# Order of three kinds of TensorE work in one step of a fused attention and expert layer

## The chip, the cores and the metric

One core of one Trainium2 chip runs the whole kernel. The metric is device time in microseconds (us) of one execution; lower is better.

## What is computed

The layer adds causal attention with low-rank keys, values and queries and rotary positions, and a mixture of eight experts (two per token) with a shared one, to its input of 16 sequences of 256 tokens with 128 channels. Cut to what matters here:

```python
x = L0_attn_x                                     # (16, 256, 128)
xn = _layernorm(x)
# attention: 16 heads, 8 + 32 elements each
q = concat([q_content, rope(q_rope)]); k = concat([k_content, rope(k_rope)])
scores = einsum('bhqd,bhkd->bhqk', q, k) * scale  # causal mask: -inf above the diagonal
out = einsum('bhqk,bhkd->bhqd', softmax(scores), v) @ W_o
# experts: top 2 of 8 by softmax(xn @ Wg), each silu(xn @ W1 + b1) @ W2 + b2, and a shared expert
x = x + out + experts(xn)
```

## The kernel before

The five engines each run one hand-written program, and counters (semaphores) join them. The attention part is a loop over beats `t` from 0 to 71 with four steps `s` from 0 to 3 in each; every engine walks the same `for t, s in beats()` and issues what falls due. A group is four heads of one sequence; there are 64 groups (`NG`), four to a sequence, and each moves through the beats as through a pipeline: projected at its beat, rotated, split into high and low parts, turned, scored, and multiplied with the values some seven beats later.

In a step TensorE (PE in the profile) issues up to three pieces of work of the same size every time, each for one head or one part of another group:

- `head_scores` (lines 1721 to 1732) makes one head's transposed scores, with the maxima already in them as two more rows of the queries: two products and a mask product (L1728, L1729, L1731). They go to one of two banks of PSUM, `ST_PS`, and ScalarE (ACT) reads them in `exponential` (L976). The piece waits until the exponential of two heads before is done, and for the first head of a group until the rows of maxima have landed by DMA.
- `scores_for_max` (lines 1695 to 1710) makes the scores of a head of a group that is two beats younger, only to find the largest of each row: L1706, L1707, L1709. VectorE (DVE) reads them in `head_max` (L1248).
- `turn_parted` (lines 1683 to 1693) transposes a quarter of a still younger group: four transposes on L1691. ACT copies the result in `put_stack` (L982) into the tile `QK`, from which the other two read.

Behind these come, in the steps where they are due, the products with the values (L1742, L1745), the turning of a pair's result (`turn_pair`, L1753, after ACT's copy `heads_out` on L1062), the projection of the next group (L1670 to L1679), the turning of a group's maxima (`turn_maxima`, L1718) and, once in four beats, the first small products of a new sequence (L1773 to L1807). The chain of the maxima runs from `head_max` to DVE's L1259, `turn_maxima`, ACT's `put_max` (L990), DVE's `low_max` (L1266), and a DMA into `QK`.

`scores_for_max`, `turn_parted`, `turn_maxima` and two rarer pieces share three banks of PSUM in a ring, `B_PS`. The function `units_at` numbers these units in the order in which they are issued, and `bank_free(k)` lets unit `k` start only when unit `k - 3` has been read. `head_scores` is no unit of the ring. Which reader a unit waits for follows from the numbers, and it changes from beat to beat, since some steps have three units.

ACT's order in a step is written out by hand: a copy of a turned result (`oT`) or `put_max` where due, then `exponential`, then in step 3 once in four beats the copies of the new sequence's stacks (L946, L951, L937, L931), in step 0 `part_heads` (L1009, the longest), then `put_stack`, then the reading of the values (L1000) or of a pair's result (L1062). DVE's order is: `rotate` (L1233) in step 1, `low_max`, `head_max`, `negative_max`, `rotate_turned` (L1240, L1241), and then the work of the router and of the next layer norm. GpSimd (POOL) adds the turned half, takes the low parts (L794) and scatters rows for the experts (L851).

After the attention part, from about 462 us on, the experts run block by block on the same engines.

Of the kernel before, what the change touches and what calls it, by code (L numbers as in the profile page):

```python
# [45 lines left out]
MAX_AT, NEG_AT, SC_AT = 14, 18, 22  # L46
# [11 lines left out]
def group(g):  # L58

    return 0 <= g < NG  # L60
# [8 lines left out]
def head_of(g, n):  # L69

    return 8 * (g % PER // 2) + 2 * n + g % 2


def staged(t, s, at):

    g, n = divmod(STEPS * t + s - at, HG)
    return (g, n) if group(g) else (None, n)
# [80 lines left out]
def bank_of(k):  # L158

    return k % B_BANKS  # L160


def freed(k):

    return k // B_BANKS + 1
# [78 lines left out]
def build(nc, x, W_kv, g_kv, W_kdec, W_vdec, W_q, W_qdec, W_krope, W_qrope, W_o,  # L244
# [8 lines left out]
    with ExitStack() as ctx:  # L253
# [267 lines left out]
        def pair_at(t):  # L521

            return (t - 6) // 2 if group(t - 6) and (t - 6) % 2 else None
# [28 lines left out]
        def beats():  # L552

            return [(t, s) for t in range(FIRST, LAST + 1) for s in range(STEPS)]
# [1077 lines left out]
        def _(pe):  # L1632
# [3 lines left out]
            def bank_free(k):  # L1636

                if k >= B_BANKS:
                    pe.wait_ge(s_bfree[bank_of(k)], freed(k - B_BANKS))
# [43 lines left out]
            def turn_parted(g, i):  # L1683

                k = UNIT_NO[g, ("t", i)]
                if i == 0:
                    pe.wait_ge(s_lo, g + 1)
                odd, j = divmod(i, NT)
                bank_free(k)
                for n in range(HG):  # L1690
                    ins = nc.tensor.transpose(B_PS[bank_of(k)][0:KQ, n * P:(n + 1) * P].bitcast(F32R),  # L1691
                                              parted(g)[:, j * PH + 2 * n + odd, :], identr[:, :])
                ins.then_inc(s_bfill, 1)

            def scores_for_max(g, n):

                k, par, h = UNIT_NO[g, ("m", n)], g // PER % 2, head_of(g, n)
                ps = B_PS[bank_of(k)]
                q, kk = QK[0:KQ, par, 0, h, :], QK[0:KQ, par, 1, h, :]
                if n == 0:  # L1700
                    for side in range(2):
                        for j in range(NT):
                            i = UNIT_NO[g // 2 * 2 + side, ("t", g % 2 * NT + j)]
                            pe.wait_ge(s_bfree[bank_of(i)], freed(i))
                bank_free(k)
                mm(ps[:, 0:T], q[:, P:T], kk, start=True, stop=False, skip_group_check=True)  # L1706
                mm(ps[:, T:3 * P], q[:, 0:P], kk[:, 0:P], start=False, stop=False, skip_group_check=True)  # L1707
                diag = ps[:, P:3 * P].rearrange("p (a c) -> p a c", a=2)
                mm(diag, identb[:, :], mask_qk[:, :].unsqueeze(1).to_broadcast([P, 2, P]), start=False, stop=True,  # L1709
                   skip_group_check=True).then_inc(s_bfill, 1)  # L1710
# [10 lines left out]
            def head_scores(g, n):  # L1721

                ps, m, par, h = ST_PS[n % 2], HG * g + n, g // PER % 2, head_of(g, n)
                q, k = QK[0:KK, par, 0, h, :], QK[0:KK, par, 1, h, :]
                if n == 0:
                    pe.wait_ge(s_mrow[g % 2], 32 * (g // 2 + 1))
                at_least(pe, s_exp, m - 1)
                mm(ps[:, P:3 * P], k[:, 0:P], q, start=True, stop=False, skip_group_check=True)  # L1728
                mm(ps[:, 0:P], k[:, P:T], q[:, P:T], start=False, stop=False, skip_group_check=True)  # L1729
                diag = ps[:, 0:2 * P].rearrange("p (a c) -> p a c", a=2)  # L1730
                mm(diag, mask_qk[:, :], identb[:, :].unsqueeze(1).to_broadcast([P, 2, P]), start=False, stop=True,  # L1731
                   skip_group_check=True).then_inc(s_st, 1)
# [43 lines left out]
            def turn_rows(b, t=-1):  # L1776

                pe.wait_ge(s_xn, NT * (b + 1))
                at_least(pe, s_turned, t + 1)
                for j in range(NT):  # L1780
                    ins = nc.tensor.transpose(ROWS_PS[b][:, j * P:(j + 1) * P], xn[:, b * NT + j, :], ident[:, :])
                ins.then_inc(s_afill if b >= 3 else s_rfill, 1)

            def small_rows(b, t=-1):

                if b == 0:
                    pe.wait_ge(s_wsplit, 1)
                pe.wait_ge(s_xl, b + 1)
                at_least(pe, s_turned, t + 1)
                for j in range(NT):  # L1790
                    for a in range(2):
                        ins = mm(SMALL_PS[b][:, j * T:(j + 1) * T], xhl[b % X_SLOTS][:, a, j * P:(j + 1) * P], wsm[:, :],
                                 start=(a == 0), stop=(a == 1))
                ins.then_inc(s_afill if b >= 2 else s_sfill, 1)
# [9 lines left out]
            def turn_key_stacks(b):  # L1804

                for j in range(NT):
                    ins = nc.tensor.transpose(KS_PS[b][0:3 * RKV, (NT + j) * P:(NT + j + 1) * P].bitcast(F32R),  # L1807
                                              ks[:, j, :, :].rearrange("p a r -> p (a r)"), identr[:, :])
                ins.then_inc(s_afill if b >= 2 else s_kfill, 1)

            def turn_stacks(b, t=-1):

                pe.wait_ge(s_small, 2 * (b + 1))
                at_least(pe, s_turned, t + 1)
                turn_query_stacks(b)
                turn_key_stacks(b)
# [54 lines left out]
            for t, s in beats():  # L1871
                if (t, s) == (0, 2):
                    pe.wait_ge(s_small, 2)
                    turn_key_stacks(0)
                    small_rows(1)
                if (t, s) == (1, 2):
                    pe.wait_ge(s_wb, 16 * 4)
                    nc.tensor.transpose(BIAS_PS[:, 0:NE * FC + NE], braw, ident[0:NE * FC + NE, 0:NE * FC + NE])\
                        .then_inc(s_biasT, 1)
                if (t, s) == (3, 1):  # L1880
                    turn_stacks(1)
                if (t, s) == (3, 2):
                    pe.wait_ge(s_mask, 4)
                    pe.wait_ge(c_a, SMALL_STEPS + 2)
                    turn_rows(2)
                if (t, s) == (5, 2):
                    pe.wait_ge(s_ones, 16 * 2)
                    pe.wait_ge(s_bias, 2)
                g, n = staged(t, s, SC_AT)
                if g is not None:  # L1890
                    head_scores(g, n)
                g, n = staged(t, s, MAX_AT)
                if g is not None:
                    scores_for_max(g, n)
                lag, i = TURN_AT[s]
                if group(t - lag):
                    turn_parted(t - lag, i)
                if (t, s) == (LAST - 3, 1):
                    hidden(0, (1,))
                if values_at(t, s) is not None:  # L1900
                    group_values(values_at(t, s))
                if s == 0 and pair_at(t - 1) is not None:
                    turn_pair(pair_at(t - 1))
                if s == 0 and group(t):
                    project(t)
                g = begun(t, s, NEG_AT)
                if g is not None:
                    turn_maxima(g)
                if s == 1 and out_batch(t) in range(B - 1):
                    turn_normed(out_batch(t))  # L1910
                if s == 2:
                    if batch_at(t, -2) is not None:
                        turn_stacks(batch_at(t, -2), t)
                    if batch_at(t, -4) is not None:
                        small_rows(batch_at(t, -4), t)
                    if rows_at(t) is not None:
                        turn_rows(rows_at(t), t)
                    if group_at(t, POS_AT) is not None:
                        count_places(group_at(t, POS_AT), t)
                if s == 3 and out_batch(t) in range(B - 1):  # L1920
                    output_projection(out_batch(t))
                if (t, s) == (LAST - 3, 0):
                    pe.wait_ge(s_turned, NG)
                    pe.wait_ge(s_v, NG)
                    hidden(0, (0,))
                if (t, s) == (LAST - 2, 1):
                    ring_empty(pe)
                    hidden(0, (2,))
                if (t, s) == (LAST - 2, 2):
                    hidden(0, (3,))  # L1930
# [84 lines left out]
```

## Time and profile before

| | us |
|---|---|
| median of three runs | 688.34 |
| the three runs | 686.59 to 688.4 |
| the profiled execution, its own time | 686.96 |
| its span from the first to the last instruction | 685.2 |
| TensorE busy in the span | 640.0 (93%) |
| TensorE's weight loads busy | 550.1 (80%) |
| VectorE busy, ScalarE busy, GpSimd busy | 527.4, 527.2, 425.4 |

A line of the profile names the line of the kernel, the engine, the operation and the tiles written and read; `bank` stands for every bank of PSUM that isn't one of the first two. In square brackets stands how long the engine had stood idle before the instruction and what ended that. Matmuls are pipelined and their ends are modelled, so for TensorE the distance between starts is what is read.

### The profile page before, as it was taken

To read this page: it belongs to the slowest core of one execution; us is meant where nothing else is said; L and a number is where in the kernel's file an instruction comes from. 1 tells how busy PE (TensorE), PEld (TensorE's weight loads), DVE (VectorE), ACT (ScalarE), POOL (GpSimd) and SP (SyncE) were. 2 spreads that over 40 slices of the span, in tenths; PEclk is the share of its full clock that TensorE was granted. 3 is DMA by queue.
4 is the path that set the end of the run, shared out by engine and by line. 5 is a ranking of instruction groups with operands and counts; after the bars stand their busy time and mean duration, and the time that the engine had idled before them with its cause. 6 is when DMAs were issued, how large, how long until landed. Compare 5 with 4: busy or idle time off the path is not lost.

```text
span 685.2 us, 16441 instructions
## 1 busy us (share of the span) xinstructions
PE 640.0 (93%) x5478; PEld 550.1 (80%) x5478; DVE 527.4 (77%) x1338; ACT 527.2 (77%) x1070; POOL 425.4 (62%) x435
## 2 busy tenths in 40 slices
PE   4789999899999999999999999987999999999994
PEld 3778888788888888888888888875788888888883
DVE  7677787777778876768777788765879977788895
ACT  3678888888888888888788888873877777777772
POOL 4878776797887888878787675850000001755783
PEclk9999999999999999999999999998999999999998
DMA  6303213032132130202120100334458777888653
GB/s 174 114 3 109 72 41 111 27 100 87 38 122 67 58 117 10 93 30 64 61 68 14 35 13 19 95 123 152 156 193 247 238 245 240 299 274 275 212 148 88
DMA packets 51969, 79.37 MB, mean 116 GB/s; under 512 B 6305, under 2 KB 31886, under 8 KB 51886
## 3 DMA queue, kind: packets, MB, share of 16 engines
q1 hardware_dynamic: 47358, 69.82, 31.8%
q0 software_dynamic: 4096, 8.40, 4.4%
q8 instruction: 45, 0.74, 0.5%
q14 instruction: 38, 0.31, 0.1%
q10 hardware_dynamic: 432, 0.10, 0.1%
HBM read 47.82 MB, written 29.88 MB: 113 GB/s over the span
## 4 chain that ended last, share of the span: by engine, by line
PE 62%; DVE 12%; POOL 11%; ACT 6%; issue 6%; DMA 1%; POOLq 0%; DVEq 0%; ACTq 0%; SPq 0%
PE bank L1691 7%; PE bank L1952 7%; PE projections L1861 5%; PE bank L1861 5%; PE bank L1742 4%; PE bank L1728 4%; PE bank L1956 3%; POOL QK L903 3%; PE bank L1731 3%; PE bank L1706 3%; PE bank L1709 3%; PE projections L1675 2%; DVE mx L1248 2%; POOL heads_parted L794 2%; ACT QK L982 2%
## 5 line engine op out<-in xcount | busy, mean ns | idle before, releaser
L982 ACT ACTIVATE QK<-bank 120x512 fp32r<-120x512 f32 x256 | 155.0, 607 | 21.3 <-PE bank L1691 15.8
L976 ACT ACTIVATE prob<-bank 128x384 f32<-128x384 f32 x256 | 128.0, 501 | 52.9 <-PE bank L1731 52.9
L903 POOL DMA_INDIRECT QK<-expert_outs,out_at x64 | 67.4, 1053 | 149.4 <-DMA expert_outs<-prob 130.8
L1248 DVE TENSOR_REDUCE mx<-bank 128x3 f32<-128x384 f32 x256 | 140.9, 551 | 21.0 <-PE bank L1709 19.7
L1691 PE MATMUL bank<-identr,heads_parted 128*120 128x128 f32 x1024 | 135.6, 257 | 9.1 <-POOL heads_parted L794 5.4
L794 POOL TENSOR_TENSOR heads_parted<-rot,heads_parted 128x640 fp32r<-128x640 f32 x64 | 99.9, 1561 | 35.3 <-ACT heads_parted L1009 34.9
L1691 PEld LDWEIGHTS bank<-identr,heads_parted 128*120 128x120 f32 x1024 | 104.6, 139 | 15.8 <-POOL heads_parted L794 6.3
L1586 DVE TENSOR_TENSOR QK<-vaug,QK 128x512 fp32r<-128x512 f32 x124 | 86.1, 697 | 28.8 <-ACT QK L1100 25.7
L789 POOL TENSOR_TENSOR rot<-rot,t 128x512 f32<-128x512 f32 x64 | 82.2, 1284 | 24.2 <-DVE t L1241 24.0
L1706 PE MATMUL bank<-QK 120*128 120x256 f32 x256 | 93.1, 364 | 3.2 <-DVE mx L1248 2.3
L1728 PE MATMUL bank<-QK 122*128 122x256 f32 x256 | 89.5, 350 | 3.2 <-DMA QK<-mT 3.0
L1009 ACT ACTIVATE heads_parted<-rot 128x1280 fp32r<-128x1280 f32 x64 | 82.3, 1286 | 2.1 <-POOL rot L789 2.0
L851 POOL DMA_INDIRECT expert_rows<-xn,place_of x64 | 65.0, 1016 | 21.4 <-issue 10.9
L1233 DVE TENSOR_TENSOR rot<-projections,rope_table 128x640 f32<-128x640 f32 x64 | 52.5, 821 | 32.6 <-PE projections L1679 30.7
L1731 PE MATMUL bank<-identb,mask_qk 128*128 128x256 bf16 x256 | 73.3, 286 | 0.0
L1709 PE MATMUL bank<-mask_qk,identb 128*128 128x256 bf16 x256 | 73.0, 285 | 0.0
L1729 PE MATMUL bank<-QK 122*128 122x128 f32 x256 | 57.1, 223 | 0.0
L1707 PE MATMUL bank<-QK 120*128 120x128 f32 x256 | 57.0, 223 | 0.0
L1706 PEld LDWEIGHTS bank<-QK 120*128 120x128 f32 x256 | 51.5, 201 | 5.1 <-ACT QK L982 3.4
L1728 PEld LDWEIGHTS bank<-QK 122*128 122x128 f32 x256 | 48.8, 191 | 5.2 <-DMA QK<-mT 3.1
L1266 DVE TENSOR_TENSOR mT<-bank,mT 4x256 fp32r<-4x256 f32 x64 | 26.4, 412 | 30.2 <-ACT mT L990 29.8
L1707 PEld LDWEIGHTS bank<-QK 120*128 120x128 f32 x256 | 49.4, 193 | 0.0
(253 smaller groups left out, 1579.9 us busy)
## 6 DMA issues: line engine op xcount, KB each, us to landing
wb<-weight_parts SPq DMA_DIRECT2D x46, 512.0 KB, 4.8
weight_parts<-wb SPq DMA_DIRECT2D x18, 512.0 KB, 3.3
rot<-expert_rows SPq DMA_DIRECT2D x23, 256.0 KB, 4.3
expert_outs<-prob SPq DMA_DIRECT2D x23, 256.0 KB, 4.9
xn<-in_L_ffn_W SPq DMA_DIRECT2D x16, 256.0 KB, 3.8
xn_parts<-wb SPq DMA_DIRECT2D x16, 256.0 KB, 2.8
heads_parted<-xn_parts SPq DMA_DIRECT2D x8, 512.0 KB, 5.0
expert_rows<-zeros SPq DMA_DIRECT2D x15, 256.0 KB
```

The lines of the kernel that those rows point to most:

```text
L794: nc.gpsimd.tensor_tensor(low_of(g), rotated(g), high_of(g)[:, :, 0:D], ALU.subtract).then_inc(s_lo, 1)
L903: nc.gpsimd.indirect_dma_start(out=gy[:, t, k, :], out_offset=None, in_=outs_d[0:READY[q] * SLOTS, :], in_offset=bass.IndirectOffsetOnAxis ...
L976: act_f(prob[:, g % 2 * HG + n, :], ST_PS[n % 2][:, 0:3 * P], ACT.Exp, scale=SCALE).then_inc(s_exp, 1)
L982: act_f(stacked(g, i), B_PS[bank_of(k)][0:KQ, :].rearrange("p (h t) -> p h t", h=HG), ACT.Copy)\
L1248: V.tensor_reduce(mx[:, g % 2, 0:3, n], B_PS[bank_of(k)][:, 0:3 * P].rearrange("p (a c) -> p a c", a=3), AX.X, ALU.max, negate=True).then_ ...
L1586: V.tensor_tensor(aparts[:, m % 2, 1, c, :], act[c], high, ALU.subtract).then_inc(s_alo, 1)
L1691: ins = nc.tensor.transpose(B_PS[bank_of(k)][0:KQ, n * P:(n + 1) * P].bitcast(F32R), parted(g)[:, j * PH + 2 * n + odd, :], identr[:, :])
L1706: mm(ps[:, 0:T], q[:, P:T], kk, start=True, stop=False, skip_group_check=True)
L1707: mm(ps[:, T:3 * P], q[:, 0:P], kk[:, 0:P], start=False, stop=False, skip_group_check=True)
L1709: mm(diag, identb[:, :], mask_qk[:, :].unsqueeze(1).to_broadcast([P, 2, P]), start=False, stop=True, skip_group_check=True).then_inc(s_bfi ...
L1728: mm(ps[:, P:3 * P], k[:, 0:P], q, start=True, stop=False, skip_group_check=True)
L1731: mm(diag, mask_qk[:, :], identb[:, :].unsqueeze(1).to_broadcast([P, 2, P]), start=False, stop=True, skip_group_check=True).then_inc(s_st, 1)
```

## The change

In each step of TensorE's program `scores_for_max` is issued ahead of `head_scores` instead of behind it; `turn_parted` stays the third. Nothing else is changed: no instruction is added or removed, the units of the ring keep their numbers, and the other engines keep their orders.

```diff
                 if (t, s) == (5, 2):
                     pe.wait_ge(s_ones, 16 * 2)
                     pe.wait_ge(s_bias, 2)
+                g, n = staged(t, s, MAX_AT)
+                if g is not None:
+                    scores_for_max(g, n)
                 g, n = staged(t, s, SC_AT)
                 if g is not None:
                     head_scores(g, n)
-                g, n = staged(t, s, MAX_AT)
-                if g is not None:
-                    scores_for_max(g, n)
                 lag, i = TURN_AT[s]
                 if group(t - lag):
                     turn_parted(t - lag, i)
```

## Rows read from the trace of the kernel before

**Rows 1.** Busy time of each engine in the attention part (36 to 462 us).

```profile
core 0: us, PE busy (x) PEld busy (x) DVE busy (x) ACT busy (x) POOL busy (x), PEclk, DMA share, GB/s
36.00:462.00 426.00, 406.61 (x4273) 359.41 (x4270) 325.07 (x917) 355.27 (x775) 333.08 (x327) 1.00 0.20 63
```

**Rows 2.** Waits from 36 to 462 us: total us, times, longest us.

```profile
ACT prob L976 <- PE bank L1731: 43.5, 60, 1.3
ACT QK L982 <- PE bank L1691: 10.9, 18, 1.5
PEld bank L1691 <- ACT QK L982: 4.0, 12, 0.4
PE bank L1706 <- DVE mx L1248: 2.3, 7, 0.5
PE bank L1691 <- DVE mx L1248: 1.4, 3, 0.5
```

**Rows 3.** Timeline of TensorE: neighbours, at 36 and 458 us.

```profile
35.70 0.52 PE L1691 MATMUL bank<-identr,heads_parted 128*120 128x128 f32 x4
36.06 0.35 PE L1706 MATMUL bank<-QK 120*128 120x256 f32 x1
...
457.69 0.28 PE L1709 MATMUL bank<-mask_qk,identb 128*128 128x256 bf16 x1
457.73 0.36 PE L1728 MATMUL bank<-QK 122*128 122x256 f32 x1
```

**Rows 4.** Timeline of TensorE and ACT around a new sequence's stacks.

```profile
243.14 0.36 PE L1728 MATMUL bank<-QK 122*128 122x256 f32 x1
...
243.44 0.36 PE L1706 MATMUL bank<-QK 120*128 120x256 f32 x1
...
243.72 0.49 ACT L976 ACTIVATE prob<-bank 128x384 f32<-128x384 f32 x1 [0.41 <-PE bank L1731]
243.75 0.53 PE L1691 MATMUL bank<-identr,heads_parted 128*120 128x128 f32 x4
...
244.90 0.61 ACT L982 ACTIVATE QK<-bank 120x512 fp32r<-120x512 f32 x1
...
245.57 0.53 PE L1691 MATMUL bank<-identr,heads_parted 128*120 128x128 f32 x4 [0.17 <-ACT QK L982]
```

**Rows 5.** Timeline of TensorE, ACT and DVE from a beat's last step.

```profile
250.48 0.55 DVE L1248 TENSOR_REDUCE mx<-bank 128x3 f32<-128x384 f32 x1
...
250.94 0.36 PE L1728 MATMUL bank<-QK 122*128 122x256 f32 x1
...
251.25 0.36 PE L1706 MATMUL bank<-QK 120*128 120x256 f32 x1
...
251.53 0.49 ACT L976 ACTIVATE prob<-bank 128x384 f32<-128x384 f32 x1
...
252.12 0.60 ACT L982 ACTIVATE QK<-bank 120x512 fp32r<-120x512 f32 x1
...
252.62 0.38 ACT L1062 ACTIVATE heads_out<-bank 128x256 f32<-128x256 f32 x1
...
253.05 0.44 PE L1753 MATMUL bank<-ident,heads_out 128*128 128x128 f32 x2
```

**Rows 6.** The same timeline, 1 to 3 us further on.

```profile
254.42 0.61 ACT L982 ACTIVATE QK<-bank 120x512 fp32r<-120x512 f32 x1
...
254.81 0.35 PE L1728 MATMUL bank<-QK 122*128 122x256 f32 x1
...
255.17 0.35 PE L1706 MATMUL bank<-QK 120*128 120x256 f32 x1
...
255.59 0.53 PE L1691 MATMUL bank<-identr,heads_parted 128*120 128x128 f32 x4
```

**Rows 7.** Timeline of TensorE and DVE in a beat with router work.

```profile
199.40 0.55 DVE L1248 TENSOR_REDUCE mx<-bank 128x3 f32<-128x384 f32 x1
...
200.00 0.52 PE L1691 MATMUL bank<-identr,heads_parted 128*120 128x128 f32 x4 [0.48 <-DVE mx L1248]
```

## The prediction

> **What bounds the kernel now.** I read the busy times by stretch first. In the attention part, where alone the changed steps lie, TensorE is busy 406.6 of 426 us, ScalarE 355.3, VectorE 325.1 [rows 1]. So TensorE sets the pace, but barely: 19 us of visible standstill are left, and ScalarE has only 71 us to spare. The second view is that of the waits. ScalarE's spare time is mostly one wait: 43.5 us in 60 waits of the exponential for the mask product L1731, the end of `head_scores` [rows 2]. ScalarE catches up, stands still until the scores come, and then has a chain of copies to do. The reader should ask next who waits for the end of such a chain. TensorE does: its transposes on L1691 wait 12 times for ScalarE's copy L982, 4.0 us by the weight loads [rows 2]. The third view, the timeline, shows these chains and how much room each has; the rest of the argument is read there.
>
> **The pieces themselves cost the same.** Each step issues the same ten matmuls; only their neighbours change. After transposes L1706 starts 0.36 us behind the first of them (35.70 to 36.06), and after the mask product L1709 `head_scores` starts 0.04 us behind (457.69 to 457.73) [rows 3]. The old neighbours agree: `head_scores` takes 0.30 us to the start of L1706 (243.14 to 243.44), and that piece 0.31 us to the start of the transposes (243.44 to 243.75) [rows 4]. The one new pair without a row is L1731 to the transposes. Its first half is a mask product of the same form as L1709's, and its second half is seen behind L1709, so I take 0 between bounds of 0 and, were one weight load no longer hidden, 0.1 us; a gain is left out, because 0.04 us is next to nothing already. So what counts is when each piece starts. A piece of scores takes 0.30 to 0.31 us (243.14 to 243.44 and 250.94 to 251.25) [rows 4, 5]. In every step the scores for the maximum come 0.31 us earlier, `head_scores` 0.31 us later, the transposes where they were. No DMA and no instruction of POOL or SP is moved. The ring's wait of `scores_for_max` now stands ahead of `head_scores`: while it lasts, `head_scores`, the transposes and all else queue behind it, and ScalarE starves.
>
> **Later scores, once per sequence.** At 243.14 TensorE issues `head_scores` of a step 3; the exponential starts at 243.72 after 0.41 us of standstill, so nothing but those scores held it. Behind it ScalarE works without a pause: three copies of stacks, then the copy L982 at 244.90, ended at 245.51. The transposes at 245.57 wait just for it [rows 4]. With scores 0.31 us later the whole chain and the transposes come 0.31 us later. Nothing hides that: TensorE stood still there already. Twelve such waits [rows 2] give 12 x 0.31 = 3.7 us.
>
> **Earlier scores for the maximum that can't start.** In the step 3 of rows 5, unit `k - 3` of L1706 is the piece read by L1248 from 250.48 to 251.03. In the new order L1706 would start at 250.94, where L1728 stands now. How long after its reader it starts is shown by rows 6: the copy L982 ends at 255.03, L1706 follows at 255.17, 0.14 later. So it starts at 251.17, 0.23 us late [rows 5, 6]. VectorE's reading doesn't come earlier, because it hangs behind `rotate` and `rotate_turned`, and these behind the projection. Then `head_scores` starts at 251.48, and its exponential 0.58 later (243.14 to 243.72 in [rows 4]) at 252.06 instead of 251.53. It ends at 252.55; before, it was over ahead of the transposes' end, so that the copy L982 could start at 252.12. Now that copy starts at 252.55, `heads_out` at 253.05 instead of 252.62, and the turning of the pair, which followed `heads_out` by 0.05 us, at 253.48 instead of 253.05 [rows 5]. That is 0.43 us for TensorE, 0.23 by the ring and 0.20 by ScalarE. The pair is turned once in two beats: some 30 times in the 60 beats with all three pieces, 30 x 0.43 = 12.9 us.
>
> **What follows it.** ScalarE carries the 0.43 us on through the next exponential and `part_heads`: the copy L982 at 254.42 moves to 254.85, ends at 255.46, and L1706 can start at 255.60. Its new place is that of L1728, 254.81 + 0.43 = 255.24, so it waits 0.36 us. The transposes of that step come at 255.60 + 0.62 = 256.22 instead of 255.59, 0.63 late [rows 6]. Part of it isn't new: they waited 0.11 us for VectorE before (0.42 behind L1706 against 0.31), and the turning of the maxima behind them waited a little too. I take 0.07 us beyond the 0.43, in every second pair of beats: 15 x 0.07 = 1.0 us.
>
> **What swallows some.** In beats with router work VectorE ends the wait: at 199.40 L1248 starts its last reduction, ended at 199.95, and the transposes follow at 200.00 [rows 7]. There are ten waits of this kind, seven of L1706 and three of L1691 [rows 2]. The 0.43 us lie ahead of them and vanish in them: 3 x 0.43 = 1.3 us for L1691. For L1706 they vanish too, but `head_scores`, which used to be done during the wait, now follows it: 7 x (0.43 - 0.31) = 0.8 us.
>
> **The sum.** 3.7 + 12.9 + 1.0 - 1.3 - 0.8 = 15.5 us. At the end of the part the last maxima come 0.3 us earlier and the last rows to be scattered, which wait for scores, 0.3 us later; I count neither. The profiled execution took 686.96 us (its span is 685.2), 1.4 below the median of 688.34. The forecast is 686.96 + 15.5 = 702.5 us.
>
> **The rivals.** *Only the stacks.* If ScalarE's copies catch up ahead of the turning of the pair, the 12.9 and 1.0 us don't arise and 3.7 are left: 690.7. For it: the pair's room is read from one place, with 0.05 us. Against it: ScalarE is at work 83% of the part, and from 251.53 to 253.00 it never stops [rows 1, 5].
>
> *No change.* If TensorE is bound by its own instructions, an order with the same instructions costs nothing: 687. For it speaks its busy share of 95% [rows 1], against it that its waits are for ScalarE and are tight within 0.06 us [rows 4]. The Trainium skill (Perfetto Trace Analysis, Identifying the Most-Contended Engine) says that TensorE's matmul busy time is a bad measure of how near it is to its limit, and names the busy share of weight loads instead. By it, with 359.4 of 426 us or 84% [rows 1], this rival loses most of its ground, and the trace agrees in so far as the waits exist.
>
> *Faster.* VectorE gets its scores 0.31 us earlier in each step. If its reductions follow, the waits of the ring for L1248 go: 2.3 + 1.4 us [rows 2], and with the few tenths hidden under modelled ends some 5 us, 682. It decides from the point at which VectorE is idle ahead of those reductions. Rows 7 speak against it: the reduction at 199.40 hangs on VectorE's own queue, not on the scores.
>
> *Every wait of the exponential counts.* All 60 waits of rows 2 grow by 0.31 us and none is swallowed, 18.6 us, with 30 x 0.23 = 6.9 of the ring's: 25.5 us, 712.5.
>
> **How the numbers follow.** The forecast has 0.60 with its own range of 696 to 709; only the stacks 0.16; every wait 0.10; no change 0.07; faster 0.07. The range from 690 to 712 takes in the first three but for their tails; left out are no change and faster, and some of the tails, together under 0.2. A measurement of this kernel can tell about 0.3% from no change, 2 us: slower by more 0.86, within it 0.07, faster by more 0.07.
>
> **What would show it.** In the profile after: the wait of the exponential for L1731 above 43.5 us; the transposes' waits for L982 at 0.7 us each instead of 0.4; L1706 waiting for L1248 in steps 3 without router work; L1753 waiting for `heads_out`; ScalarE's and VectorE's busy times unchanged; and nothing different behind 462 us but the shift. I am wrong if L1706 starts on time in step 3, because L1248 has moved with it, or if the distance from L1753 to the step before it doesn't grow.

## The result

The changed kernel takes 694.77 us (median of four runs, 694.62 to 696.81) against 687.84 us before (median of four, 686.59 to 688.4): 6.9 us slower. The ratio is 1.011, with a 95% interval from 1.0086 to 1.0135, so 6 to 9 us. The forecast was 702.5 us, 15.5 more than the profiled execution of before; the direction and the mechanism hold, and the size is about half of what was forecast. The profiled execution after took 694.67 us, its span is 692.9 us: 7.7 us more than before on both counts.

TensorE is busy for 643.6 us instead of 640.0 by its modelled ends, its weight loads for 548.8 instead of 550.1, the other engines for what they were busy before to within 3 us. So the time went mostly into waits. This is the view of the waits of the kernel after, from 36 to 469 us (the waiting instruction, the one waited for, total us, times, longest us):

```profile
ACT prob L976 <- PE bank L1731: 70.9, 117, 1.4
...
PEld bank L1706 <- ACT QK L982: 7.9, 18, 0.8
...
PEld bank L1706 <- DVE mx L1248: 6.6, 31, 1.0
PEld bank L1691 <- ACT QK L982: 6.6, 12, 0.7
...
PEld bank L1753 <- ACT heads_out L1062: 5.1, 28, 0.4
...
PE projections L1792 <- DVE t L1241: 1.5, 4, 0.4
```

Against [rows 2]: the exponential's waits for the scores grew from 43.5 us in 60 to 70.9 in 117; the wait of the copy L982 for the transposes shrank from 10.9 us in 18 to 3.3 in 4, because now the exponential ahead of it is late. The transposes L1691 wait for L982 for 6.6 us in 12 places, which were 4.0 us in 12. L1706 now waits 31 times for L1248 and 18 times for L982, and the turning of the pair L1753 waits 28 times for `heads_out`. The last line is one that shrank, and that the prediction had not looked at. In the kernel before, the same view has no wait of L1753 for `heads_out`, and:

```profile
PE projections L1792 <- DVE t L1241: 4.3, 13, 0.4
...
PEld bank L1706 <- ACT QK L982: 3.4, 7, 0.6
...
PEld bank L1706 <- DVE mx L1248: 0.8, 2, 0.6
```

**One sequence followed through.** The starts of the same instruction of TensorE in both traces, over the four beats of one sequence:

| instruction | before | after | later by |
|---|---|---|---|
| transposes of a step 3 with stacks | 243.75 | 248.44 | 4.69 |
| transposes of the next step 0 | 245.57 | 250.57 | 5.00 |
| turning of the maxima, L1718 | 250.81 | 255.81 | 5.00 |
| transposes of the next step 3 | 251.56 | 256.72 | 5.16 |
| turning of the pair, L1753 | 253.05 | 258.31 | 5.26 |
| transposes of step 2 | 255.59 | 261.02 | 5.43 |
| small products, L1792 | 256.74 | 261.86 | 5.12 |
| transposes of a step 3 | 264.77 | 270.04 | 5.27 |
| turning of the pair, L1753 | 266.26 | 271.63 | 5.37 |
| transposes of step 2 | 269.16 | 274.73 | 5.57 |
| transposes of the next step 3 with stacks | 270.89 | 276.34 | 5.45 |

One sequence costs 5.45 - 4.69 = 0.76 us: 0.31 around the stacks, 0.26 up to the pair, 0.17 in the step 2 behind it, then 0.31 comes back at the small products; the second half adds 0.15, 0.10 and 0.20 and gives 0.12 back.

The chain of the stacks, from the timeline of the kernel after (start, length, engine, line), answers to [rows 4]:

```profile
248.14 0.36 PE L1728 MATMUL bank<-QK 122*128 122x256 f32 x1
...
248.72 0.49 ACT L976 ACTIVATE prob<-bank 128x384 f32<-128x384 f32 x1 [0.41 <-PE bank L1731]
...
249.90 0.61 ACT L982 ACTIVATE QK<-bank 120x512 fp32r<-120x512 f32 x1
...
250.57 0.44 PE L1691 MATMUL bank<-identr,heads_parted 128*120 128x128 f32 x3 [0.37 <-ACT QK L982]
```

Each step of the chain has the distance of before (0.58, 1.18 and 0.67 us); only its head, L1728, stands 0.31 us later in its step. TensorE's standstill at the end grew from 0.17 to 0.37 us by modelled ends. (This view ends at 250.8 us, so it counts three of the four transposes.)

The stretch that answers to [rows 5]:

```profile
255.48 0.55 DVE L1248 TENSOR_REDUCE mx<-bank 128x3 f32<-128x384 f32 x1
...
256.09 0.39 PE L1706 MATMUL bank<-QK 120*128 120x256 f32 x1
...
256.41 0.36 PE L1728 MATMUL bank<-QK 122*128 122x256 f32 x1
...
257.00 0.49 ACT L976 ACTIVATE prob<-bank 128x384 f32<-128x384 f32 x1 [0.40 <-PE bank L1731]
257.38 0.59 ACT L982 ACTIVATE QK<-bank 120x512 fp32r<-120x512 f32 x1
...
257.86 0.39 ACT L1062 ACTIVATE heads_out<-bank 128x256 f32<-128x256 f32 x1
...
258.31 0.44 PE L1753 MATMUL bank<-ident,heads_out 128*128 128x128 f32 x2
```

L1706 starts as soon as L1248 has ended (255.48 + 0.55 = 256.03), 0.06 us later. The scores follow, the exponential 0.59 us behind them, and the copy starts 0.38 us behind the start of the exponential, 0.11 before its end.

The step 2 behind it, and what takes the lateness back, answer to [rows 6]:

```profile
259.66 0.62 ACT L982 ACTIVATE QK<-bank 120x512 fp32r<-120x512 f32 x1
...
260.42 0.36 PE L1706 MATMUL bank<-QK 120*128 120x256 f32 x1 [0.20 <-ACT QK L982]
...
261.30 0.41 DVE L1241 TENSOR_TENSOR t<-projections,rope_table 128x256 f32<-128x256 f32 x1
...
261.86 0.71 PE L1792 MATMUL projections<-wsm,wb 128*128 128x256 f32 x4
```

and in the kernel before:

```profile
256.74 0.71 PE L1792 MATMUL projections<-wsm,wb 128*128 128x256 f32 x4 [0.32 <-DVE t L1241]
```

Before, TensorE came to the small products early and stood 0.32 us for VectorE's rotation. After, it comes late and doesn't stand. Over the part this wait shrank by 2.8 us, from 13 places to 4.

### The profile page after: what moved, and what is told of

Same layout as the page of the kernel before. It is cut to its first block, busy times and chain, and to the rows that moved or that the text cites. A ratio compares the mean times of both kernels' runs of the same rounds, so it can differ in the third digit from the quotient of the medians.

```text
span 692.9 us, 16441 instructions
## 1 busy us (share of the span) xinstructions
PE 643.6 (93%) x5478; PEld 548.8 (79%) x5478; DVE 528.4 (76%) x1338; ACT 524.8 (76%) x1070; POOL 424.6 (61%) x435
## 4 chain that ended last, share of the span: by engine, by line
PE 64%; ACT 11%; DVE 8%; POOL 8%; issue 6%; DMA 1%; POOLq 0%; ACTq 0%; DVEq 0%; SPq 0%
PE bank L1952 7%; PE bank L1691 6%; PE projections L1861 5%; PE bank L1861 5%; PE bank L1706 5%; PE bank L1742 5%; ACT QK L982 4%; ACT heads_parted L1009 3%; PE bank L1956 3%; PE bank L1731 3%; PE bank L1709 3%; PE bank L1728 3%; POOL QK L903 2%; PE projections L1675 2%; PE bank L1718 2%
## 5 line engine op out<-in xcount | busy, mean ns | idle before, releaser
L982 ACT ACTIVATE QK<-bank 120x512 fp32r<-120x512 f32 x256 | 155.0, 606 | 8.4 <-PE bank L1691 7.8
L1248 DVE TENSOR_REDUCE mx<-bank 128x3 f32<-128x384 f32 x256 | 140.7, 550 | 8.2 <-PE bank L1709 7.2
L1691 PE MATMUL bank<-identr,heads_parted 128*120 128x128 f32 x1024 | 135.9, 258 | 9.8 <-POOL heads_parted L794 4.9
L1691 PEld LDWEIGHTS bank<-identr,heads_parted 128*120 128x120 f32 x1024 | 106.0, 139 | 14.5 <-ACT QK L982 6.6
L1706 PE MATMUL bank<-QK 120*128 120x256 f32 x256 | 90.9, 355 | 7.7 <-ACT QK L982 4.0
L1728 PE MATMUL bank<-QK 122*128 122x256 f32 x256 | 93.4, 365 | 2.8 <-DMA QK<-mT 2.6
L1709 PE MATMUL bank<-mask_qk,identb 128*128 128x256 bf16 x256 | 73.2, 286 | 0.0
L1731 PE MATMUL bank<-identb,mask_qk 128*128 128x256 bf16 x256 | 73.2, 286 | 0.0
L1706 PEld LDWEIGHTS bank<-QK 120*128 120x128 f32 x256 | 48.5, 189 | 19.0 <-ACT QK L982 7.9
L1728 PEld LDWEIGHTS bank<-QK 122*128 122x128 f32 x256 | 52.0, 203 | 3.5 <-DMA QK<-mT 2.7
L1729 PEld LDWEIGHTS bank<-QK 122*128 122x128 f32 x256 | 49.5, 193 | 0.0
```

The lines of the kernel that those rows point to most:

```text
L982: act_f(stacked(g, i), B_PS[bank_of(k)][0:KQ, :].rearrange("p (h t) -> p h t", h=HG), ACT.Copy)\
L1248: V.tensor_reduce(mx[:, g % 2, 0:3, n], B_PS[bank_of(k)][:, 0:3 * P].rearrange("p (a c) -> p a c", a=3), AX.X, ALU.max, negate=True).then_ ...
```

## The experiments

The theory: later scores hold ScalarE's copies, and early maximum scores stand in the ring with all else behind them. Its rivals are named with each run. Times of before are those measured on the same chip with the run.

**Which step costs.** Four kernels have the new order in one step of the beat each:

```diff
-                g, n = staged(t, s, SC_AT)
-                if g is not None:
-                    head_scores(g, n)
-                g, n = staged(t, s, MAX_AT)
-                if g is not None:
-                    scores_for_max(g, n)
+                for work, at in (((scores_for_max, MAX_AT), (head_scores, SC_AT)) if s == 0 else
+                                 ((head_scores, SC_AT), (scores_for_max, MAX_AT))):
+                    g, n = staged(t, s, at)
+                    if g is not None:
+                        work(g, n)
```

Step 0 (`s == 0`):

> The scores for the maximum come first in step 0 of each beat alone; steps 1 to 3 keep the old order. Theory of the waits (later scores hold ScalarE's copies, earlier maximum scores stand in the ring ahead of everything): the exponential of step 0 is already behind ScalarE's own queue (at 252.88 it has no standstill before it), so nothing gets later by it, and L1706's reader in this step is done just in time; 0 to +0.6 us. Rival of the neighbours (each swapped pair costs a hidden weight load, the same in every step): a quarter of the 7 us of the whole change, +1.7 us. Rival of a hidden gain (VectorE is served 0.3 us earlier): -1 us or more in at least one of the four steps.

Measured: 687.38 against 686.91 us, ratio 1.0007 (0.999 to 1.0023).

Step 1 (`s == 1`):

> The new order in step 1 alone. Theory of the waits: L1248 of step 1 stands behind the rotation and the transposes of step 2 wait for that, whatever the order; the exponential of step 1 has a standstill before it behind odd projections, but the copies behind it have over 1 us of room; 0 to +0.5 us. Rival of the neighbours: +1.7 us. Rival of a hidden gain: -1 us or more in one of the four.

Measured: 686.87 against 686.91 us, ratio 1.0006 (0.9993 to 1.002).

Step 2 (`s == 2`):

> The new order in step 2 alone. Theory of the waits: in one beat of four L1706 waits for the copy L982 of two steps before and head_scores behind it, so the transposes come 0.18 us later, 15 times, 2.7 us; the small products L1792 and the stacks L1799 behind them stood waiting 0.2 to 0.3 us anyway, so 0 to +1.5 us is left. Rival of the neighbours: +1.7 us. Rival of a hidden gain: -1 us or more in one of the four.

Measured: 687.34 against 686.91 us, ratio 1.0011 (0.9999 to 1.0024).

Step 3 (`s == 3`):

> The new order in step 3 alone. Theory of the waits: this step holds the later stack copies (12 x 0.31 = 3.7 us), L1706's wait for the reading of the step before (29 x 0.14 = 4.1 us) and the later turning of the pair (29 x 0.08 = 2.4 us), less up to 15 x 0.25 = 3.8 us that vanishes in waits of the small products: +5 to +7 us, nearly all of the change. Rival of the neighbours: +1.7 us. Rival of a hidden gain: more than the 7 us of the whole change, since other steps give some back.

Measured: 694.69 against 686.91 us, ratio 1.0121 (1.0093 to 1.0149), 7.8 us by the medians and 8.3 by the ratio.

Step 3 alone costs as much as the whole change; it is somewhat above the 5 to 7 us expected. The other three are within 0.5 us of before by the medians, and their intervals reach up to 1.4 to 1.65 us. A cost of the new neighbours, 1.7 us in each step, is just ruled out, and no step gains 1 us. The waits of TensorE in the kernel with the new order in step 3 (36 to 469 us) are those of the change:

```profile
PEld bank L1691 <- ACT QK L982: 8.1, 13, 0.7
...
PEld bank L1706 <- DVE mx L1248: 7.1, 32, 1.0
PEld bank L1753 <- ACT heads_out L1062: 6.9, 28, 0.4
```

**The stacks apart from the rest.** The same edit with `s == 3 and batch_at(t, -2) is not None`, so only in the one beat of four in which ScalarE has stacks to copy:

> The new order in step 3 alone, and there only in the beats in which ScalarE has a new sequence's stacks to copy (one beat in four). Theory of the late scores: the exponential, three copies and L982 come 0.31 us later, and the transposes of the next step 0 wait for them; 12 to 15 times 0.31 us, +3 to +4.7 us. Rival, that only the ring counts (L1706 stands and all behind it): in these beats L1706 of step 3 has 0.4 us of room, so 0.

Measured: 690.81 against 686.74 us, ratio 1.0055 (1.0035 to 1.0076), 3.8 us by the ratio. And with `s == 3 and batch_at(t, -2) is None`, in the other three:

> The new order in step 3 alone, and there only in the three beats of four without stack copies. Theory: what is left of step 3 without the late stack copies, +3 to +5 us (L1706's wait of 0.14 us and the pair's turning 0.08 us later, twice in four beats, one of the two partly swallowed). Rival, that only the ring counts: all of step 3, +7 to +8 us. Rival, that only the stack copies count: 0.

Measured: 689.72 against 686.74 us, ratio 1.0041 (1.0029 to 1.0054), 2.8 us, just under the 3 to 5 expected. The two together are 6.6 us by the ratio, where step 3 has 8.3 (6.4 to 10.2). The traces agree more closely: from 36 us to the last scores ahead of the wait for the last maxima (L1728, at 464.46 us before) the two lose 4.1 and 3.7 us, and that of step 3 loses 7.9. Their waits part cleanly. The first has, from 36 to 466 us,

```profile
PEld bank L1691 <- ACT QK L982: 8.1, 13, 0.7
...
PEld bank L1706 <- DVE mx L1248: 0.8, 2, 0.6
```

and the second

```profile
PEld bank L1706 <- DVE mx L1248: 7.2, 32, 1.0
PEld bank L1753 <- ACT heads_out L1062: 6.9, 28, 0.4
...
PEld bank L1691 <- ACT QK L982: 4.0, 12, 0.4
```

In the beats with stacks the ring has room, and yet they cost 3.8 us: the later scores alone do that. In the others the wait for L982 is the 4.0 us of before, and the ring's wait and the pair's come together.

**ScalarE's copy ahead of the stacks.** In step 3, `put_stack` moves from behind the stack copies to ahead of them, in the kernel before and in the changed one:

```diff
+                lag, i = TURN_AT[s]
+                if s == 3 and group(t - lag):
+                    put_stack(t - lag, i)
                 b = batch_at(t, -2)
                 if s == 3 and b is not None:
                     put_query_stacks(b)
...
                 lag, i = TURN_AT[s]
-                if group(t - lag):
+                if s != 3 and group(t - lag):
                     put_stack(t - lag, i)
```

> The kernel before, but in step 3 ScalarE copies the turned quarter (L982) ahead of the new sequence's stacks instead of behind them. Theory: the 12 waits of the transposes of step 0 for that copy, 0.41 us each, 4.7 us in all, go; the stacks come 0.5 us later and their readers, the odd projections 1.3 us on, have that room: -2 to -4.7 us. Rival, that the wait only moves (the stacks or the small products become late instead): -0.5 to +2 us.

Measured: 686.36 against 686.74 us, ratio 0.9987 (0.9975 to 1.0).

> The changed kernel with the same order in ScalarE's step 3. Theory: the waits of the transposes of step 0, 0.6 to 0.7 us each here, go, about 12 x 0.6 = 7 us off the changed kernel, 687 us; the distance between this kernel and the one before with the same edit falls from 7 us to 3 to 4 us, because the late stack copies no longer count. Rival, that the distance comes from the ring alone: it stays at 7 us.

Measured: 692.88 against 686.74 us, ratio 1.0079 (1.0054 to 1.0103).

Both expectations failed: the first gains at most 1.7 us, where 2 to 4.7 were expected, and the distance between the two stays at 6.5 us. In the first, the waits of the transposes for the copy are gone, and each beat with stacks saves 0.4 us: in that of [rows 4] `head_scores` is 0.92 us behind the kernel before ahead of the stacks (243.14 to 244.06) and 0.53 behind them (247.98 to 248.51). The time was lost elsewhere. The edit puts `put_stack` ahead of all that ScalarE copies in a step 3. The copy of the small products L937 doesn't fall due together with the stacks L946 and L951, but in a beat of its own, and there it is put off too. VectorE's work for the router hangs on it, up to L1351, which reads `projections`, and the odd projections L1675 wait for that. The timeline of the edited kernel before (its lines are three higher from 1041 on), in a beat without stacks:

```profile
119.41 0.60 ACT L982 ACTIVATE QK<-bank 120x512 fp32r<-120x512 f32 x1
...
119.90 0.34 ACT L937 ACTIVATE smt<-projections 128x208 f32<-128x208 f32 x1
...
121.47 0.22 DVE L1354 TENSOR_TENSOR rank<-projections,ebase 128x64 f32<-128x64 f32 x1
...
121.84 0.36 PE L1678 MATMUL projections<-wkr,wb 128*128 128x256 f32 x1 [0.72 <-DVE rank L1354]
```

and of the kernel before:

```profile
118.62 0.34 ACT L937 ACTIVATE smt<-projections 128x208 f32<-128x208 f32 x1
...
120.20 0.22 DVE L1351 TENSOR_TENSOR rank<-projections,ebase 128x64 f32<-128x64 f32 x1
...
120.57 0.36 PE L1675 MATMUL projections<-wkr,wb 128*128 128x256 f32 x1
```

From 36 to 462 us this wait is noted for 2.1 us in 3 places, where it was 0.2 in one, and once the odd projections wait 0.41 us for the low part of the rows (at 51.35). So the wait moved, as the rival had it, in part by the edit's own side effect; the other losses, in smaller pieces, are not followed here. In the changed kernel with the edit L1706 waits 8.3 us in 18 places for L982 (L1709 there), against 3.6 us in 6 in the edited kernel before, and the pair waits 3.8 us in 19 places for `heads_out`, against 0.2 in one: the rest of the change went on costing. By the traces, up to the last scores ahead of the wait for the last maxima, the distance between the two kernels is 7.9 us with the edit and 9.5 without. It did fall, by 1.6 us, and not by the 3.7 of the stacks; why not by all of it stays open.

**The scores the other way.** If later scores cost time, earlier ones should save it. In the kernel before, the scores of step 3 are issued at the end of step 2, behind the turning of the maxima and ahead of a new sequence's transposes and small products:

```diff
                 g, n = staged(t, s, SC_AT)
-                if g is not None:
+                if g is not None and s != 3:
                     head_scores(g, n)
...
                 if s == 2:
+                    g, n = staged(t, 3, SC_AT)
+                    if g is not None:
+                        head_scores(g, n)
                     if batch_at(t, -2) is not None:
                         turn_stacks(batch_at(t, -2), t)
```

> The kernel before with the scores of step 3 moved the other way: issued at the end of step 2, right behind the turning of the maxima and ahead of a new sequence's stacks, small products and rows. Theory of the late scores: ScalarE's chain with the stack copies starts up to 0.41 us earlier (its standstill there), and the 12 waits of the transposes of step 0 for L982, 0.41 us each, go: -4 to -5 us. The scores also fill the wait of the small products L1792 for the rotation, 13 times 0.3 us: up to -4 us more, together -5 to -9 us. Rival, that the distance between the two pieces of scores, and not the time of the scores, made the difference: 0 to -1 us.

Measured: 678.46 against 687.05 us, ratio 0.9873 (0.9832 to 0.9914): 8.6 us faster than before, and 16 below the 694.77 of the changed kernel. The timeline in the same beat as [rows 4]:

```profile
237.73 0.36 PE L1728 MATMUL bank<-QK 122*128 122x256 f32 x1
...
238.55 0.46 ACT L976 ACTIVATE prob<-bank 128x384 f32<-128x384 f32 x1
...
239.72 0.57 ACT L982 ACTIVATE QK<-bank 120x512 fp32r<-120x512 f32 x1
...
240.34 0.53 PE L1691 MATMUL bank<-identr,heads_parted 128*120 128x128 f32 x4
```

The exponential starts without a standstill ahead of it, the copy is done at 240.29, and the transposes at 240.34 have no idle time noted. Its list of waits no longer has the transposes waiting for L982, nor the small products L1792 waiting for the rotation: the scores fill that wait.

The same edit on the changed kernel, so with the maximum scores first in steps 0 to 2:

> The same with the scores for the maximum first in steps 0 to 2, as in the changed kernel. Theory: steps 0 to 2 cost next to nothing, so it is within 2 us of the kernel before with the scores of step 3 moved ahead. Rival, that steps 0 to 2 were only covered by the waits in step 3: +3 us or more against that kernel.

Measured: 683.14 against 687.05 us, ratio 0.994 (0.992 to 0.9959). It is 4.7 us slower than the kernel just above, not within 2, so this expectation fell: steps 0 to 2 are not free. The waits of TensorE from 36 to 456 us show where they cost, first with the old order in steps 0 to 2, then with the new:

```profile
PEld bank L1706 <- ACT QK L982: 3.7, 7, 0.7
```

```profile
PEld bank L1706 <- ACT QK L982: 10.6, 20, 1.0
```

The kernel with the new order in step 2 alone has this wait as well, 8.9 us in 17 places from 36 to 462 us, at next to no cost. There the stacks L1799 and the small products L1792 came late into waits that stood behind it: by their weight loads 2.4 and 7.7 us before, 0.3 and 6.9 with that order. With the scores ahead, 2.4 us of the two are left in the kernel above, so little is there to take the lateness back. That fits the rival, that later waits had covered steps 0 to 2 in the change, but it isn't shown: the three steps were not run together with the old order in step 3.

**The pair's copy first.** The new order in step 3, and ScalarE copies `heads_out` ahead of `put_stack` there (the five lines of the copy move above the call, with nothing else changed):

```diff
+                if s == 3 and pair_at(t) in range(NG // 2 - 1):
+                    ...
+                    act_f(heads_out[:, :], PV_PS[:, 0:T], ACT.Copy).then_inc(s_ev, 1)
                 lag, i = TURN_AT[s]
                 if group(t - lag):
                     put_stack(t - lag, i)
```

> The new order in step 3 alone, and ScalarE copies the pair's result (heads_out) ahead of the turned quarter L982 there. Theory: of the 8 us of step 3, the 4.3 us with which the turning of the pair comes later (29 times 0.15 us) are ScalarE's queue behind the late exponential; with heads_out first, the pair doesn't wait, and L982, 0.4 us later, has room: +3.5 to +5 us against the kernel before. Rival, that the pair's delay is not ScalarE's queue: +8 us as before. Rival, that the queue only passes the wait on to L982 and from there to L1706: +6 to +9 us, with more waits of L1706 for L982.

Measured: 693.04 against 687.05 us, ratio 1.0085 (1.0061 to 1.011), 5.8 us by the ratio. The waits of TensorE, from 36 to 469 us:

```profile
PEld bank L1706 <- ACT QK L982: 5.0, 15, 0.7
...
PEld bank L1753 <- ACT heads_out L1057: 0.4, 1, 0.4
```

The pair's 28 waits are gone, so they were ScalarE's queue. But L982, now 0.4 us later, is waited for instead: by L1706 15 times, where it was 5 times and 2.3 us with the new order in step 3 alone. L1762 waits 6.8 us for L982 as well, by modelled ends, where it waited 3.5. That is the last rival of the expectation. Of the 4.3 us of the pair some 2 were saved: the two intervals overlap (4.2 to 7.6 here, 6.4 to 10.2 for step 3), but up to the last scores ahead of the wait for the last maxima the traces lose 6.0 us here and 7.9 there.

**VectorE reads the maximum first.** The kernel with the new order in step 3 of the beats without stacks, and on VectorE:

```diff
-                if s == 1 and group(t):
+                if s == 2 and group(t):
                     rotate_turned(t)
```

which puts the second half of the rotation behind the reading L1248 of step 2.

> As the kernel with the new order in step 3 of the three beats of four without stack copies, but VectorE reads the maximum of step 2 (L1248) ahead of the second half of the rotation (L1240, L1241) instead of behind it. Theory of the ring: L1706 of step 3 then finds its bank read 0.7 us earlier, and the 0.14 us with which the first transposes of step 3 came late, some 30 times (4.1 us), go. Rival, that these 0.14 us are the later exponential or a cost of the new neighbours: they stay. The rotation comes 0.5 us later, which may make the small products L1792 wait up to 13 x 0.5 us more, so the whole is between 0 and +7 us against the kernel before, and the place of the 0.14 us decides.

Measured: 711.15 against 686.3 us, ratio 1.0355 (1.0328 to 1.0383), 24.8 us slower, far outside the 0 to 7 expected. The place that was to decide did: L1706 waits for L1248 3 times instead of 32. In the 29 places in which the first transposes of step 3 had come 0.14 us later behind the work ahead of the scores, 4.1 us in all, they come 0.4 us earlier in all. The list has L1753 waiting for `heads_out` once instead of 28 times, but the timeline still shows the link:

```profile
251.16 0.53 PE L1691 MATMUL bank<-identr,heads_parted 128*120 128x128 f32 x4
...
252.30 0.39 ACT L1062 ACTIVATE heads_out<-bank 128x256 f32<-128x256 f32 x1
...
252.75 0.44 PE L1753 MATMUL bank<-ident,heads_out 128*128 128x128 f32 x2
```

L1753 starts 0.06 us behind the end of `heads_out`, and 1.59 us behind the transposes of step 3, as in the changed kernel (256.72 to 258.31); in the kernel before it was 1.49 us (251.56 to 253.05). These are the medians of the 30 places of each kernel too. So the later exponential alone makes the pair 0.10 us late, with no wait of the ring ahead of it, and the ring's 0.14 us is a cost of its own. But the later rotation cost far more than I allowed. From 36 to 485 us:

```profile
PE projections L1799 <- DVE t L1241: 12.0, 14, 0.9
PE projections L1792 <- DVE t L1241: 11.4, 14, 0.8
...
PEld bank L1706 <- DVE mx L1248: 1.0, 3, 0.4
```

The transposes of the stacks L1799 wait for the rotation too, which I had not counted, and L1792, which waited 3.2 us in 13 places without the later rotation, waits 11.4 in 14. The two are 20.2 us of the some 22 by which this kernel is slower than the one that it was made from.

## Why the prediction was right, and where it was off

*What bounds the part*, the wait of ScalarE for the scores and of TensorE for ScalarE's copies: right. The exponential's waits grew as said, though the transposes' waits for L982 only from 0.33 to 0.55 us each (the 0.4 and 0.7 of the prediction are the longest), and the step with the scores moved ahead shows the same link from the other side.

*The pieces themselves cost the same*: right; L1709 to L1728 stayed at 0.04 us, L1731 to the transposes came out the same (248.40 to 248.44), and steps 0 to 2 alone show no cost of a new neighbour.

*Later scores, once per sequence*, 3.7 us: right, 0.30 or 0.31 us in each of the twelve places in the run of the stack beats, and 3.8 us there in all.

*Earlier scores for the maximum that can't start*, 12.9 us: the mechanism holds, with 31 waits of L1706 and 28 of the pair, but each came to 0.26 us and not 0.43. Two durations were taken from the wrong row. The release of L1706 I took as 0.14 us from [rows 6]; where it truly waited in this place it started 0.06 us behind its reader. And I let the copy L982 start at the exponential's end, 0.49 us behind its start; it starts 0.38 us behind. [rows 5] could have said so: there `heads_out` starts at 252.62, 0.10 us ahead of the end of L982. By the last run above, the 0.26 us are 0.14 to 0.16 of the ring and 0.10 of ScalarE, where the prediction had 0.23 and 0.20. Thirty times 0.26 is 7.8 us, 5.1 less.

*What follows it*, +1.0 us: the step that failed in kind. L1706 does wait for the copy, 0.20 us by modelled ends, and the transposes come later by 0.17 more. But the small products behind it stood 0.32 us for VectorE's rotation before the change, 13 times and 4.3 us, and that took 0.31 us back. Per sequence the term is 0.17 - 0.31 + 0.20 - 0.12 = -0.06 us. I had counted as swallowing only the waits that L1248 ends, and not those that another engine ends on the same stretch of TensorE.

*What swallows some*, 2.1 us: about right. Fifteen sequences at 0.76 us would be 11.4; the transposes at 451.95 us come 9.0 us late, the scores at 464.46 us 9.5. Which waits took it isn't shown: of the ten, the three of L1691 are gone, and the seven of L1706 grew from 2.3 to 3.5 us by modelled ends.

*The end*, which I left at nothing: there the delay falls from 9.5 to 7.7 us. `head_scores` ahead of the wait for the last maxima's DMA starts 9.50 us late (464.46 to 473.96), behind it 8.78 (468.29 to 477.07), and 6 us further on 7.70 (474.27 to 481.97). The first 0.7 us are that wait: 2.96 us before, 2.55 after, but 2.61 to 4.10 in the traces of the experiments, so a few tenths can't be put down to the order. The other 1.1 us are a stretch at the lower clock, which was unusually long in the profiled execution of before (below). So part of what brings the measured time below the 9.5 us is chance.

*The number.* 694.77 us lies inside the stated range of 690 to 712, but below the 696 to 709 of the forecast itself: the wide range, made to take in the rivals, holds it, and the sum doesn't. The medians of before taken with the experiments are 686.3 to 687.05 us, against which the changed kernel is 7.7 to 8.5 us slower; that too is about half of 15.5.

*The rivals.* Only the stacks (690.7) is ruled out as the whole by the run of the other beats; no change and faster by the measured interval; every wait (712.5) by the time itself: the exponential's waits grew by 27.4 us and the kernel by 6.9. That steps 0 to 2 don't matter, which the single-step runs seem to say, is not so: with the scores of step 3 moved ahead they cost 4.7 us. In the beats without stacks step 3 puts in 4.1 us by the ring (29 times 0.14) and 3.0 by the exponential (30 times 0.10), of which 2.8 were left in the run of these beats (3.7 by its trace); later waits took the rest.

## What to carry to other kernels

Before moving work later on a busy engine, list its standing waits behind the place, whoever ends them: a delay costs only what no later wait takes back, and here a third of it was taken back by a wait for another engine. Where one engine stands idle for another's result and then has a queue of copies for which the first engine waits, move that result earlier: about 0.5 us of it, in the beats with other work in front (L1799 at 242.66 ahead of the scores at 243.14), was worth 8.6 us. Costs of single places need not add up to that of the whole: three steps that cost 0.5 us or less each alone, by the medians, cost 4.7 together once the scores of the fourth were moved; try the combination. And look in the timeline before calling a wait gone: a link can hold an engine within 0.06 us without standing in the list of waits.

## What the runs showed of the hardware

Near the end of the attention part TensorE stands still for the last maxima, and its clock falls. The stretches below are, by column: us, busy time of TensorE, its weight loads, VectorE, ScalarE and GpSimd, granted clock, DMA share, GB/s. Before:

```profile
465.50:468.30 2.80, 0.01 (x1) 0.01 (x1) 1.42 (x3) 0.06 (x1) 0.00 (x0) 0.83 0.79 295
468.30:470.00 1.70, 1.70 (x11) 1.02 (x15) 0.00 (x0) 0.49 (x1) 0.00 (x0) 0.50 0.13 46
...
472.00:474.00 2.00, 1.71 (x7) 1.22 (x6) 1.83 (x10) 0.92 (x3) 0.00 (x0) 0.50 0.01 4
```

After:

```profile
474.40:477.00 2.60, 0.11 (x1) 0.00 (x0) 1.39 (x3) 0.49 (x1) 0.00 (x0) 1.00 0.77 299
...
478.00:480.00 2.00, 2.00 (x22) 1.32 (x15) 0.03 (x1) 0.54 (x2) 0.00 (x0) 0.50 0.04 8
480.00:482.00 2.00, 1.70 (x10) 1.28 (x9) 1.86 (x9) 1.15 (x3) 0.00 (x0) 0.71 0.01 4
```

In both, the clock is granted in full (2.4 GHz) until TensorE has stood nearly idle, and goes to half (1.2 GHz) for a while behind it. Before, 0.50 is granted through 468.3 to 474; after, from 478 to 480 and for some of the 2 us behind. Added up from windows of 1 us, half the clock is granted for 6.8 us before and for 3.4 us after. From the first product of `head_scores` to the second it is 0.36 us there (470.82 to 471.18), and 0.20 in full clock (476.53 to 476.73).

The shorter wait is not what made the stretch shorter. The traces of the twelve experiments have the same wait and the same fall: eleven have 3.4 us at half the clock, behind waits of 2.61 to 4.10 us (4.10 in that of step 0), and one has 6.8, the kernel before with ScalarE's copy first, behind 4.09. What decides between 3.4 and 6.8 us is not shown here. A single profiled execution can so differ from another by about a microsecond at this place, whatever the change.
